# A table of per-step sums gathered, scanned and scattered: the same work in another order, with the next stage's first loads moved into it

**Profiler page.** One profiled execution on the slowest core, in us unless ns is written; L12 is line 12 of the kernel. 1 busy time (PEld: TensorE's weight loads), 2 busy tenths in 40 slices (PEclk: granted clock), 3 DMA queues, 4 the chain that ended last, 5 costly groups with the idle time before them and its releaser, 6 DMA issues. The chain is left out here.

```text
span 5019.9 us, 104718 instructions
## 1 busy us (share of the span) xinstructions
PE 3605.8 (72%) x17661; PEld 2816.2 (56%) x17661; DVE 3945.2 (79%) x10092; ACT 2522.2 (50%) x6113; POOL 3479.0 (69%) x3821
## 2 busy tenths in 40 slices
PE   6777777777777777767676677667766776663887
PEld 4555555555555555545465566566656665552665
DVE  4899999998989989966577777777777777773886
ACT  4444444444444444435455555555555555542776
POOL 3777777777777777731577777777777777762666
PEclk8899989999989999989788888888888888886999
DMA  6665555555555555556687777777777777762221
GB/s 197 198 205 175 165 160 160 162 164 158 162 160 163 160 161 162 162 166 194 183 231 228 222 228 227 229 223 228 230 225 226 228 228 224 227 203 69 67 75 46
DMA packets 1040006, 914.04 MB, mean 182 GB/s; under 512 B 147571, under 2 KB 956199, under 8 KB 1039951
## 3 DMA queue, kind: packets, MB, share of 16 engines
q0 software_dynamic: 134992, 334.41, 24.7%
q10 hardware_dynamic: 439632, 340.91, 20.7%
q1 hardware_dynamic: 465327, 238.13, 16.6%
HBM read 516.21 MB, written 396.77 MB: 182 GB/s over the span
## 5 line engine op out<-in xcount | busy, mean ns | idle before, releaser
L612 POOL DMA_INDIRECT c_x<-table_f,c_idx x1664 | 1570.2, 944 | 558.8 <-issue 472.9
L1196 POOL DMA_INDIRECT e_qv<-table_qv,e_idx x1664 | 1575.4, 947 | 527.5 <-issue 474.8
L779 PE MATMUL c_ps_s<-c_msg,c_hot 128*128 128x256 f32 x3328 | 926.9, 427 | 498.1 <-DVEq L729 451.4
L779 PEld LDWEIGHTS c_ps_s<-c_msg,c_hot 128*128 128x128 f32 x3328 | 655.1, 207 | 745.5 <-DVE c_out L739 605.0
L1392 PE MATMUL e_ps_o<-e_rhs,e_hot 128*128 128x144 f32 x3328 | 639.3, 331 | 425.9 <-DVE e_out L1280 266.2
L1280 DVE SCALAR_TENSOR_TENSOR e_out<-e_out,same_block,e_ps_o 128x144 f32<-128x144 f32 x1664 | 604.8, 363 | 363.6 <-DMA table_sums<-e_out 177.1
L739 DVE SCALAR_TENSOR_TENSOR c_out<-c_out,same_block,c_ps_s 128x256 f32<-128x256 f32 x1664 | 788.9, 474 | 37.2 <-DMA table_sums<-c_out 36.4
L1392 PEld LDWEIGHTS e_ps_o<-e_rhs,e_hot 128*128 128x128 f32 x3328 | 508.8, 214 | 546.6 <-DVE e_out L1280 482.4
L624 ACT ACTIVATE c_hid<-c_ps_h 128x256 f32<-128x256 f32 x416 | 159.5, 383 | 1095.6 <-PE c_ps_h L759 1063.6
L1209 ACT ACTIVATE e_apart<-column,rel 128x128 f32<-128x128 f32 x1664 | 531.4, 390 | 97.2 <-issue 52.3
L1373 PE MATMUL e_ps_k<-e_keys,e_hot_t 128*128 128x128 f32 x3328 | 550.3, 320 | 2.6 <-DVE e_prod L1302 2.0
(11 more groups left out here) (239 smaller groups left out, 4889.6 us busy)
## 6 DMA issues: line engine op xcount, KB each, us to landing
table_sums<-c_out ACTq DMA_DIRECT2D x416, 512.0 KB
table_sums<-e_out ACTq DMA_DIRECT2D x416, 288.0 KB
e_keys<-table_k SPq DMA_DIRECT2D x1664, 64.0 KB
c_attr<-in_attr SPq DMA_DIRECT2D x1664, 4.0 KB
c_x<-table_f,c_idx POOLq DMA_INDIRECT x1664
e_qv<-table_qv,e_idx POOLq DMA_INDIRECT x1664
table_resets<-reset SPq DMA_DIRECT2D x8, 1664.0 KB
e_reset<-table_resets SPq DMA_DIRECT2D x104, 128.0 KB
```

Of the source, the lines that this page charges most:

```text
L612: gp.indirect_dma_start(x_src[:, u % 4, k, :], None, g.f0, bass.IndirectOffsetOnAxis(ap=idx[:, h, c:c + 1], axis=0)).then_inc(gathered[u % ...
L779: last = nc.tensor.matmul(ps_s[u % 2][k // 2][:, W0 * (k % 2):W0 * (k % 2) + W0], hot[:, u % 2, k, :], msg[:, u % 2, k, :], start=True, st ...
L1196: gp.indirect_dma_start(qv[:, h, c, :], None, g.qv, bass.IndirectOffsetOnAxis(ap=idx[:, h, c:c + 1], axis=0)).then_inc(gathered[h][q], 16)
```

**Old kernel.**

- time, median of 3: 5024.07 us (5019.69 to 5032.23)
- the profiled execution: time, span: 5021.57 us, 5019.9 us
- busy over the span: PE 72%, DVE 79%, ACT 50%, POOL 69%
- first gather of `chain_sums` on GpSimd: at 4524.24 us
- last store of the scatters issued: at 4596.03 us
- first VectorE instruction of `finish_attention`: at 4610.37 us

**Reference program.**

```python
scores = einsum('ehd,ehd->eh', q[row], k[col]) / sqrt(D)          # row, col: edges and self loops
smax = segment_max(scores, col); exp = exp(scores - smax[col])
ssum = segment_sum(exp, col)
out = segment_sum(v[row] * (exp / (ssum[col] + 1e-8))[..., None], col)
x1 = _layernorm(x + out.reshape(n, C) @ Wo + bo, g1, b1)
ffn = gelu(x1 @ Wf1 + bf1, approximate=False) @ Wf2 + bf2
return _layernorm(x1 + ffn, g2, b2)
```

**Change tried.**

- In `chain_sums` each gather has a semaphore of its own, and the 39 turns go gather by gather in the order TOP, DEN, ACC.
- The reset row is built before the wait for the turned rows. The forward scan waits for the last TOP part alone.
- The chain maxima are turned back while VectorE makes the differences; ScalarE does these 13 evictions ahead of its exp.
- Weighting and the two sum scans go in four quarters of 416 steps, each scan going on from the last column of the quarter before. After each quarter the finished blocks of 128 are turned back, and each scatter waits for its own block.
- The five constant loads of the last stage, and the own rows and values of its chunks 0 and 1, are issued from the sync queue in `chain_sums`, into buffers that outlive it.
- In the last stage the chain rows of a chunk are loaded ahead of its own rows.

```diff
@@ -1436,8 +1436,8 @@
         spread = sb(name + "spread", [HEADS, C])
         weight = sb(name + "weight", [HEADS, S])
         ps = pb(name + "ps", [P, 8, 512])
+        gathered = [sem(f"{name}gathered{c}") for c in range(SC)]
         loaded = sem(name + "loaded")
-        gathered = sem(name + "gathered")
         pe_ok = sem(name + "pe")
         ev_ok = sem(name + "ev")
         total_ok = sem(name + "total")
@@ -1451,33 +1451,65 @@
         wide_ok = sem(name + "wide")
         wide_used = sem(name + "wideused")
         block = ctx.enter_context(nc.Block())
-        jobs = [(c, i) for i in reversed(range(len(parts))) for c in range(SC)]
+        ACC, DEN, TOP = range(3)
+        jobs = [(c, i) for c in range(SC) for i in (TOP, DEN, ACC)]
+        full = [0] + [(q + 1) * NQ // P for q in range(4)]
+        backs = [(c, TOP) for c in range(SC)] + [(c, i) for c in range(SC) for i in (DEN, ACC)]
+        after_quarter = lambda q: SC + 2 * full[q]
 
         @block.sync
         def _(sp):
             sp.dma_start(keep[:, :], g.keep[0:S].unsqueeze(0).broadcast_to([P, S])).then_inc(loaded, 16)
+            sp.dma_start(g.wo[:, :], a["wo"]).then_inc(g.w_in, 16)
+            sp.dma_start(g.wf1[:, :], a["wf1"]).then_inc(g.w_in, 16)
+            sp.dma_start(g.wf2[:, :, :], a["wf2"].rearrange("(c p) n -> p c n", p=P)).then_inc(g.w_in, 16)
+            sp.dma_start(g.bf1[:, :], a["bf1_t"]).then_inc(g.w_in, 16)
+            sp.dma_start(g.vecs[:, :, :], a["vecs"].unsqueeze(0).broadcast_to([P, 6, C])).then_inc(g.w_in, 16)
+            for b in range(2):
+                _, lasts = nc.values_load_multi_w_load_instructions(
+                    g.own_row[0:1, b * CH:(b + 1) * CH], engines=(mybir.EngineType.SP,), min_val=0, max_val=S,
+                    skip_runtime_bounds_check_because=IN_RANGE)
+                for k, row in enumerate(lasts):
+                    sp.dma_start(g.own[:, b, k, :], g.sums1[bass.ds(row * P, P), :]).then_inc(g.own_ok[b], 16)
+                sp.dma_start(g.values[:, b, :, :],
+                             g.qv[b * CH * P:(b + 1) * CH * P, C:2 * C].rearrange("(h p) w -> p h w", p=P)
+                             ).then_inc(g.values_ok[b], 16)
 
         @block.tensor
         def _(pe):
-            pe.wait_ge(gathered, 16 * SC)
             for n, (c, i) in enumerate(jobs):
                 lo, hi = parts[i]
+                if i == TOP:
+                    pe.wait_ge(gathered[c], 16)
                 if n >= 4:
                     pe.wait_ge(ev_ok, n - 3)
                 nc.tensor.transpose(ps[0:hi - lo, n % 4, 0:P], row_in[:, c, lo:hi], g.ident[:, :]).then_inc(pe_ok, 1)
-            pe.wait_ge(weighed, 1)
-            pe.wait_ge(spread_ok, 1)
-            pe.wait_ge(ev_ok, len(jobs))
-            for k in range(4):
+
+            def turn_back(first, last):
+                for n in range(first, last):
+                    c, i = backs[n]
+                    lo, hi = parts[i]
+                    if n >= 4:
+                        pe.wait_ge(row_ok, n - 3)
+                    nc.tensor.transpose(ps[:, 4 + n % 4, 0:hi - lo], total[i][:, c * P:(c + 1) * P],
+                                        g.ident[0:hi - lo, 0:hi - lo]).then_inc(back_ok, 1)
+
+            def widen(k):
                 nc.tensor.matmul(ps[:, k, 0:NQ], spread[:, :], weight[:, k * NQ:(k + 1) * NQ], start=True,
                                  stop=True).then_inc(wide_ok, 1)
+
             pe.wait_ge(total_ok, 1)
-            for n, (c, i) in enumerate(jobs):
-                lo, hi = parts[i]
-                if n >= 4:
-                    pe.wait_ge(row_ok, n - 3)
-                nc.tensor.transpose(ps[:, 4 + n % 4, 0:hi - lo], total[i][:, c * P:(c + 1) * P],
-                                    g.ident[0:hi - lo, 0:hi - lo]).then_inc(back_ok, 1)
+            turn_back(0, SC)
+            pe.wait_ge(ev_ok, len(jobs))
+            pe.wait_ge(spread_ok, 1)
+            pe.wait_ge(weighed, 1)
+            widen(0)
+            widen(1)
+            for q in range(4):
+                pe.wait_ge(total_ok, q + 2)
+                turn_back(after_quarter(q), after_quarter(q + 1))
+                if q < 2:
+                    widen(q + 2)
 
         @block.scalar
         def _(act):
@@ -1486,10 +1518,11 @@
                 act.wait_ge(pe_ok, n + 1)
                 nc.scalar.activation(turned[i][:, c * P:(c + 1) * P], ps[0:hi - lo, n % 4, 0:P],
                                      ACT.Copy).then_inc(ev_ok, 1)
-            act.wait_ge(diff_ok, 1)
-            nc.scalar.activation(weight[:, :], weight[:, :], ACT.Exp).then_inc(weighed, 1)
-            for n, (c, i) in enumerate(jobs):
+            for n, (c, i) in enumerate(backs):
                 lo, hi = parts[i]
+                if n == SC:
+                    act.wait_ge(diff_ok, 1)
+                    nc.scalar.activation(weight[:, :], weight[:, :], ACT.Exp).then_inc(weighed, 1)
                 act.wait_ge(back_ok, n + 1)
                 nc.scalar.activation(row_out[:, c, lo:hi], ps[:, 4 + n % 4, 0:hi - lo],
                                      ACT.Copy).then_inc(row_ok, 1)
@@ -1497,34 +1530,37 @@
         @block.vector
         def _(v):
             link = Chain(v, dve)
+            acc, den, top = turned
             v.wait_ge(loaded, 16)
-            v.wait_ge(ev_ok, len(jobs))
-            acc, den, top = turned
-            link(v.tensor_scalar(reset[:, 0:S], keep[0:HEADS, :], -1.0, BIG, ALU.add, ALU.mult))
+            v.tensor_scalar(reset[:, 0:S], keep[0:HEADS, :], -1.0, BIG, ALU.add, ALU.mult)
             link(v.memset(reset[:, S:S + 1], -BIG))
-
+            v.wait_ge(ev_ok, 3 * SC - 2)
             link(v.tensor_tensor_scan(weight[:, :], reset[:, 0:S], top[:, :], -BIG, ALU.add, ALU.max))
-            link(v.tensor_tensor_scan(total[2][:, ::-1], reset[:, 1:S + 1][:, ::-1], weight[:, ::-1], -BIG,
+            link(v.tensor_tensor_scan(total[TOP][:, ::-1], reset[:, 1:S + 1][:, ::-1], weight[:, ::-1], -BIG,
                                       ALU.add, ALU.max))
-            link(v.tensor_tensor(weight[:, :], top[:, :], total[2][:, :], ALU.subtract))
+            v.nop().then_inc(total_ok, 1)
+            link(v.tensor_tensor(weight[:, :], top[:, :], total[TOP][:, :], ALU.subtract))
             v.nop().then_inc(diff_ok, 1)
+            v.wait_ge(ev_ok, 3 * SC)
             v.wait_ge(weighed, 1)
-            link(v.tensor_tensor(den[:, :], den[:, :], weight[:, :], ALU.mult))
-            for k in range(4):
-                v.wait_ge(wide_ok, k + 1)
-                link(v.tensor_tensor(acc[:, k * NQ:(k + 1) * NQ], acc[:, k * NQ:(k + 1) * NQ],
-                                     ps[:, k, 0:NQ], ALU.mult))
-            for i in range(2):
-                link(v.tensor_tensor_scan(total[i][:, :], keep[0:turned[i].shape[0], :], turned[i][:, :], 0.0,
+            for q in range(4):
+                lo, hi = q * NQ, (q + 1) * NQ
+                before = lambda i: 0.0 if q == 0 else total[i][:, lo - 1:lo]
+                link(v.tensor_tensor(den[:, lo:hi], den[:, lo:hi], weight[:, lo:hi], ALU.mult))
+                link(v.tensor_tensor_scan(total[DEN][:, lo:hi], keep[0:HEADS, lo:hi], den[:, lo:hi], before(DEN),
                                           ALU.mult, ALU.add))
-            v.nop().then_inc(total_ok, 1)
+                v.wait_ge(wide_ok, q + 1)
+                link(v.tensor_tensor(acc[:, lo:hi], acc[:, lo:hi], ps[:, q, 0:NQ], ALU.mult))
+                link(v.tensor_tensor_scan(total[ACC][:, lo:hi], keep[:, lo:hi], acc[:, lo:hi], before(ACC),
+                                          ALU.mult, ALU.add))
+                v.nop().then_inc(total_ok, 1)
 
         @block.gpsimd
         def _(gp):
             for c in range(SC):
                 gp.indirect_dma_start(row_in[:, c, :], None, g.sums1,
                                       bass.IndirectOffsetOnAxis(ap=g.chain_src[:, c:c + 1], axis=0)
-                                      ).then_inc(gathered, 16)
+                                      ).then_inc(gathered[c], 16)
 
             gp.memset(spread[:, :], 1.0).then_inc(wide_used, 1)
             gp.wait_ge(wide_used, 1)
@@ -1534,7 +1570,7 @@
             gp.affine_select(out=spread[:, :], in_=spread[:, :], compare_op=ALU.is_ge, fill=0.0, base=HD - 1,
                              pattern=[[-1, C]], channel_multiplier=HD).then_inc(spread_ok, 1)
             for c in range(SC):
-                gp.wait_ge(row_ok, len(jobs) - SC + c + 1)
+                gp.wait_ge(row_ok, SC + 2 * (c + 1))
                 gp.indirect_dma_start(g.chains1, bass.IndirectOffsetOnAxis(ap=g.chain_idx[:, c:c + 1], axis=0),
                                       row_out[:, c, :], None).then_inc(scattered, 16)
             gp.wait_ge(scattered, 16 * SC)
...
@@ -1621,23 +1649,19 @@
 
         @block.sync
         def _(sp):
-            sp.dma_start(wo[:, :], a["wo"]).then_inc(w_in, 16)
-            sp.dma_start(wf1[:, :], a["wf1"]).then_inc(w_in, 16)
```

(30 more changed lines are left out.)

**Predicted.** The chain from gather to the last stage's first loads was taken to lie on the path in full; 22.9 us (barrier earlier) + 5.3 (loads) - 1 (later landings) = 27.2 us saved, about 4997 us, range 4988 to 5008.

**Outcome.** The kernel now needs 0.56% less time.

The changed kernel takes 4998.95 us (median of five, 4992.60 to 5002.55); the kernel before takes 5026.3 us in the runs beside it (median of five, 5019.69 to 5032.23). The ratio is 0.9944, with a 95% interval of 0.9930 to 0.9959: 27.35 us less, an interval of about 21 to 35 us.

A forecast was written before the change was run, and what follows sets the result against it.

The forecast's parts named there:

- 1 us set aside: Gathers: about 2 MB more loaded beside them was allowed to make them land later, costing 1 us.
- Up to the scans: Gathers to forward scan: evictions keep pace with gathers and the reset leaves the path, about 8.5 us saved.
- From the end of the exp to the first scatter: Only one quarter precedes the first scatter: 4 us instead of 18.7; the barrier comes 22.9 us earlier.
- The scatters, forecast to stay 16.3 us long: The 13 scatters keep 1.28 us each, GpSimd setting the pace, since a 3.2 us quarter feeds three (3.8 us).
- The last stage's loads, issued earlier and with the chain rows first: Start of last stage: only chain rows load there, VectorE starts at about 3.3 us instead of 8.62, 5.3 us saved.
- The way to a slower kernel: Last stage: late own rows cost 1.5 us in each of 23 chunks, 34.5 us, about 5031 us; slower by over 0.3%: 0.02.

**Why the prediction was right, and the step that failed.**

**The cause.** The stage that joins the sums of chains stands alone between two stages, behind barriers, so its chain of gather, turn, scan, weigh, turn back and scatter counts in full. The change removed almost no work and overlapped the links: from the first gather to the last norm the traces show 489.57 us before and 465.26 us after, 24.3 us less. Each part was undone alone and timed up to VectorE's first instruction in the last stage, 61.77 us from the first gather in the changed kernel and 86.13 before. With all scatters held until the last block it came 10.03 us later, with the turns held until the last gather 6.98 us, and with the last stage's loads put back in place and order 5.51 us. The scatters beside the scans are thus the largest single part. The three make 22.5 of the 24.4 us; the remaining 1.8 us, the reset built ahead among it, was not undone by itself.

**The time.** Forecast were 4997 us, a gain of 27.2 us; measured were 4998.95 us and 27.35 us, with an interval of about 21 to 35 us. The trace holds 24.3 us of gain, so the sum was about 3 us too generous: the first scatter came 1.2 us less early than forecast and the scatters then stretched by 2.7 us, while 1 us set aside was not needed. That the two totals agree to 0.15 us is luck. In the profiled executions the stages ahead of the change, which it does not touch, differ by 5.19 us (first gather at 4524.24 and 4529.43 us), and in 17 later runs the kernel before had a median of 5020.4 us instead of 5026.3.

**Up to the scans, forecast 8.5 us.** Measured 8.16 us. The turns kept pace with the gathers as forecast: three evictions take 0.58 to 0.70 us, and gathers start 1.25 us apart. With all turns held until the last gather, the scans started 7.1 us later than in the changed kernel; the other 1.06 us is what the reset built ahead and the rest of the reordering bring. The forecast left out that the reset would run beside a gather: that gather took 1.54 us instead of 0.94, and from the first gather to the last 15.56 us passed instead of 14.98. In each of the four other kernels with the reset moved, one of which has none of the moved loads, again only the gather beside the reset is longer, 1.39 to 1.71 us.

**From the end of the exp to the first scatter, forecast 4 us, and the first scatter 22.9 us earlier.** Measured 4.99 us (29.73 to 34.72 us from the first gather) and 21.72 us. A quarter of VectorE's work took 3.66 us (4559.26 to 4562.92 us) and turning back the first block 1.23 us more. The mechanism held; the term was 1 us short.

**The scatters, forecast to stay 16.3 us long.** This step failed: "The 13 scatters stay 16.3 us long". They took 19.04 us, 18.08 from first start to last start instead of 15.35. GpSimd did set the pace, with 0.30 us between scatters throughout, but the forecast took each scatter's 0.97 us from a stretch where VectorE was idle. Beside VectorE the first six took 1.29 to 1.54 us, and each ended 0.78 to 0.84 us after the scan under which it had started. Three explanations were open: VectorE, the DMA queue, or the engines that turn back. The changed trace already has 0.97 us beside TensorE and ScalarE. With every scatter held until VectorE was done, all 13 took 0.97 to 1.02 us. With work added to VectorE beside those 13 they took 2.53, 1.57 and 3.27 us beside operations with two inputs in SBUF, 1.70 and 1.47 us beside one-input operations, and 0.97 us beside products with one input in PSUM. VectorE's SBUF work is the cause, and it cost 2.73 us.

The Trainium skill, SBUF — State Buffer, § Who interferes with whom, says that a VectorE instruction with two SBUF inputs contends with a GpSimd instruction that reads SBUF, and one with at most one SBUF input outside the two-port modes does not. The run with work added to VectorE agrees, 2.53 and 3.27 us against 0.97 us. The same section of the Trainium skill infers that `tensor_tensor` does not stall descriptor generation; for these indirect scatters the run shows otherwise (2.53 and 1.57 us, started under two such products), and the measurement decides.

**The last stage's loads, issued earlier and with the chain rows first, forecast 5.3 us.** Measured 5.44 us: VectorE starts 3.18 us after the stage's first load instead of 8.62 us. With the loads and their order put back it was 8.58 us again.

**1 us set aside for gathers that land later beside the moved loads.** It was not needed. From the last gather's start to the first turn of its rows 2.52 us passed (4544.99 to 4547.51 us), before 2.59 us (4539.22 to 4541.81), though the DMA engines were 0.68 busy from 4529 to 4548 us in the changed kernel.

**The way to a slower kernel: a chunk's own rows, now loaded behind its chain rows, late in every chunk, 34.5 us.** Nothing of it: from the first VectorE instruction of the last stage to the last norm 403.44 us passed before and 403.49 us after.

**What to carry to other kernels.**

Where a short stage stands alone between barriers, write out its chain of engines and ask of every link whether it can begin on a part of the last one's output; here such a start, 12.46 us earlier at the scatters, brought 9.73 us at the last of them. A load that needs nothing from the stage can be issued inside it, and the load that the next stage waits for goes first in its queue (5.44 us here). Before counting on a GpSimd scatter or gather at its duration, ask what VectorE runs beside it. Here a scatter that starts under an operation with two SBUF inputs ends 0.78 to 0.89 us after that operation, so its loss grows with the operation's length (0.97 us alone, 3.27 us beside a scan of 3.61 us); beside products with an input in PSUM it lost nothing.
